# Attention with a 1x1 convolution: order of turns, projections and maxima in a two-bank PSUM ring, and a fifth score bank in the last pass

**Trace summary.** How to read it: one execution, slowest core, us unless ns; L and a number is a source line. 1 busy time by engine, 2 the same in 40 slices (tenths; PEclk the granted TensorE clock), 3 DMA queues, 4 the chain that set the end, 5 groups by cost and what they waited for, 6 DMA issues and landing times.

```text
span 440.5 us, 10771 instructions; the slowest of 8 cores (439.0 to 440.5 us)
## 1 busy us (share of the span) xinstructions
PE 407.9 (93%) x3368; PEld 253.0 (57%) x3368; DVE 332.5 (75%) x570; ACT 313.7 (71%) x619; POOL 127.3 (29%) x124
## 2 busy tenths in 40 slices
PE   7999899998988999899989999899999998999996
PEld 6654556664554565555645665466555665555665
DVE  5959889987776887778867887688777887654555
ACT  4856688787874776667757777477766776678883
POOL 5523745410533332112221231223211322123220
PEclk9999999999999999999999999999999999999997
DMA  7701020000000020002000200002000300020011
GB/s 194 233 12 44 1 73 28 14 2 14 1 1 1 25 64 1 2 0 86 1 2 2 58 28 2 1 11 76 1 1 1 86 2 0 1 74 2 14 59 37
DMA packets 11217, 13.87 MB, mean 31 GB/s; under 512 B 3961, under 2 KB 5977, under 8 KB 11165
## 3 DMA queue, kind: packets, MB, share of 16 engines
q1 hardware_dynamic: 10977, 13.01, 10.4%
q10 hardware_dynamic: 188, 0.19, 0.2%
HBM read 7.81 MB, written 3.15 MB: 25 GB/s over the span
## 4 chain that ended last, share of the span: by engine, by line
PE 72%; DVE 14%; issue 7%; ACT 4%; DMA 2%; SPq 0%; DVEq 0%; ACTq 0%
PE acc_bank L799 24%; PE m_bank L652 11%; PE s_bank L751 8%; PE s_bank L753 7%; PE s_bank L764 7%; DVE part_max L1147 6%; DVE p_lo L1262 4%; PE y_bank L753 2%; PE y_bank L751 2%; ACT s_bank L1054 2%; DVE x_part_max L1175 2%; DMA x_stage<-x_parts 1%; PE m_bank L843 1%; PE s_bank L742 1%; PE s_bank L786 1%
## 5 line engine op out<-in xcount | busy, mean ns | idle before, releaser
L1147 DVE TENSOR_REDUCE part_max<-m_bank 128x1 f32<-128x512 f32 x256 | 169.6, 684 | 55.4 <-PE m_bank L652 54.9
L1046 ACT ACTIVATE p_hi<-s_bank 128x512 f16<-128x512 f32 x200 | 119.0, 595 | 94.3 <-PE s_bank L764 82.6
L799 PE MATMUL acc_bank<-v_ops,p_hi 128*128 128x193 f16 x1024 | 157.6, 247 | 0.1
L799 PE MATMUL acc_bank<-v_ops,p_lo 128*128 128x97 f16 x1024 | 149.0, 207 | 0.0
L1262 DVE TENSOR_TENSOR p_lo<-s_bank,p_hi 128x512 f16<-128x512 f32 x192 | 127.4, 684 | 23.2 <-ACT s_bank L1054 23.2
L545 POOL TENSOR_TENSOR p_lo<-x_stage,p_hi 128x512 f16<-128x512 f32 x63 | 72.7, 1155 | 241.9 <-ACT x_stage L1054 194.7
L1054 ACT ACTIVATE s_bank<-s_bank 128x512 f32<-128x512 f32 x192 | 115.1, 599 | 0.0
L799 PEld LDWEIGHTS acc_bank<-v_ops,p_lo 128*128 128x128 f16 x1024 | 97.8, 97 | 29.1 <-issue 21.6
L799 PEld LDWEIGHTS acc_bank<-v_ops,p_hi 128*128 128x128 f16 x1024 | 100.0, 98 | 23.1 <-issue 3.6
L652 PE MATMUL m_bank<-q_hi,k_hi 96*128 96x512 f16 x256 | 97.3, 381 | 5.4 <-DVE part_max L1147 5.2
L751 PE MATMUL s_bank<-k_hi,q_lo 128*128 128x512 f16 x168 | 63.8, 380 | 1.4 <-DMA k_lo<-max_rows 1.1
(11 more groups left out here) (181 smaller groups left out, 375.9 us busy)
## 6 DMA issues: line engine op xcount, KB each, us to landing
x_stage<-x_parts SPq DMA_DIRECT2D x16, 256.0 KB, 7.4
x_stage<-x SPq DMA_DIRECT2D x8, 384.0 KB, 3.6
y<-x_stage SPq DMA_DIRECT2D x14, 192.0 KB, 2.4
v_all<-q_hi SPq DMA_DIRECT2D x4, 136.0 KB
v_all<-k_hi SPq DMA_DIRECT2D x14, 34.0 KB
y<-x_stage SPq DMA_DIRECT2D x4, 96.0 KB, 1.8
q_lo<-q_hi SPq DMA_DIRECT2D x2, 128.0 KB
q_hi<-q_hi SPq DMA_DIRECT2D x2, 120.0 KB
```

The costliest lines, as they stand in the source:

```text
L799: last = nc.tensor.matmul(acc_bank[s // 2][:, a:a + width], parts[:, g % P_RING, k], v_ops[:, t, 0:width], start=(starts and s % 2 == 0 an ...
L1046: nc.scalar.activation(p_hi[:, g % P_RING, :], s, ACT.Exp, bias=P_SHIFT, scale=exp_scale)
L1147: nc.vector.tensor_reduce(part_max[:, kt, qb:qb + 1], m_of("max", number)[:, :], axis=AX.X, op=ALU.max).then_inc(max_taken, 1)
```

**Timings so far.**

- time, median of 3 runs: 441.66 us (441.05 to 441.68)
- span of the profiled execution, slowest core: 440.5 us (other cores from 439.0 us)
- TensorE matmuls busy: 407.9 us, 93%
- VectorE busy: 332.5 us, 75%
- ScalarE busy: 313.7 us, 71%
- GpSimd busy: 127.3 us, 29%
- chain that ended last: TensorE 72%, VectorE 14%, issue 7%, ScalarE 4%, DMA 2%
- granted TensorE clock, mean of each core: 0.994 to 1.000 of full speed

**Computes.**

```python
t = jnp.einsum('bchw,oc->bohw', x, Wt) + bt[None, :, None, None]     # x: (8, 192, 64, 64), 96 channels each of Q, V, K
Qf, Vf, Kf = (part.reshape(B, 96, 4096) for part in (Q, V, K))
score = jnp.einsum('bcq,bck->bqk', Qf, Kf) / 96 ** 0.5
index = jax.nn.softmax(score, axis=1)                                # over q, for each k
out = jnp.einsum('bcq,bqk->bck', Vf, index).reshape(B, 96, H, W)
out = jnp.einsum('bchw,oc->bohw', out, Wd) + bd[None, :, None, None]
return out + x
```

**Modification.** In passes 3 to 8 the turn (four 3) and the projections (fours 4 and 5) are issued between the third and the fourth maximum product of their four, on TensorE and in the order of uses of the two banks; VectorE adds the residual of a projection ahead of the fourth maximum. The last pass has no maxima: its turn and projections use `m_bank[0]`, and `m_bank[1]` takes the scores of every eighth tile, so that the scores have five banks there. The splits of k3 and k4 on ScalarE and the high part of the output weights move to later tiles of pass 3.

```diff
-    WD_AT = (3, 9)
+    WD_AT = (3, 13)
     RAW_HI_AT = {...
-                 (3, 1): ("k", 3), (3, 5): ("k", 4)}
+                 (3, 9): ("k", 3), (3, 17): ("k", 4)}
     RAW_COPY_AT = {...
-                   (2, 8): ("k", 2), (3, 2): ("k", 3), (3, 6): ("k", 4)}
+                   (2, 8): ("k", 2), (3, 10): ("k", 3), (3, 18): ("k", 4)}
...
     for p in range(FIRST, LAST_PASS + 1):
         for b in range(FOURS):
-            M_USES += [("max", MAX_BASE[of] + n) for of, n in maxima_of_four(p, b)]
-            if b == TURN_FOUR:
+            maxima = [("max", MAX_BASE[of] + n) for of, n in maxima_of_four(p, b)]
+            M_USES += maxima[:-1]
+            if b == TURN_FOUR and p < LAST_PASS:
                 M_USES.append(("turn", p - FIRST))
-            if b in PROJECT_FOURS:
+            if b in PROJECT_FOURS and p < LAST_PASS:
                 M_USES.append(("project", HALVES * (p - FIRST) + PROJECT_FOURS.index(b)))
+            M_USES += maxima[-1:]
...
         def s_of(g):
+            if g >= BASE[LAST_PASS] and (g - BASE[LAST_PASS]) % (2 * FOUR) == 2 * FOUR - 1:
+                return m_bank[1]
             return s_bank[g % S_RING] if g < BASE[FIRST] else later_s_bank[(g - BASE[FIRST]) % FOUR]
 
         def m_of(*use):
-            return m_bank[M_USE_AT[use] % M_RING]
+            return m_bank[M_USE_AT[use] % M_RING] if use in M_USE_AT else m_bank[0]
 
         def wait_m_free(eng, *use):
+            if use not in M_USE_AT:
+                eng.wait_ge(max_taken, MAXES * CHUNKS)
+                eng.wait_ge(y_done, use[1] if use[0] == "project" else HALVES * use[1])
+                return
...
         def wait_later_s_free(eng, g):
             at = g - BASE[FIRST]
-            if at == FOUR - 1:
+            of_last = g - BASE[LAST_PASS]
+            if of_last == 2 * FOUR - 1:
+                eng.wait_ge(max_taken, MAXES * CHUNKS)
+                eng.wait_ge(y_done, HALVES * (CHUNKS - 2))
+            elif of_last >= 2 * FOUR and of_last % FOUR == FOUR - 1:
+                wait_s_free(eng, g - 2 * FOUR)
+            elif at == FOUR - 1:
...
# TensorE, one four of tiles
-                    for n, g in enumerate(sums):
-                        add_pv(g)
-                        for of, i in due[n:n + 1]:
+                    for n in range(FOUR):
+                        for g in sums[n:n + 1]:
+                            add_pv(g)
+                        for of, i in due[n:n + 1][:FOUR - 1 - n]:
                             max_product(of, i)
...
-                    for of, i in due[len(sums):]:
-                        max_product(of, i)
                     if b == TURN_FOUR:
                         turn_att(p - FIRST)
                     if b in PROJECT_FOURS:
                         project(p - FIRST, PROJECT_FOURS.index(b))
+                    for of, i in due[FOUR - 1:]:
+                        max_product(of, i)
...
# VectorE, the end of the same four
-                    for of, n in due[2:]:
+                    for of, n in due[2:3]:
+                        take_max(of, n)
+                    if b in PROJECT_FOURS:
+                        add_x(p - FIRST, PROJECT_FOURS.index(b))
+                    for of, n in due[3:]:
                         take_max(of, n)
                     if b == TURN_FOUR:
                         turned_att_lo(p - FIRST)
-                    if b in PROJECT_FOURS:
-                        add_x(p - FIRST, PROJECT_FOURS.index(b))
```

**After the run.** The edit saved 1.6% of the run time.

The changed kernel takes 434.06 us (median of 4 runs, 433.54 to 435.25), the kernel before 441.65 us in the same comparison. The ratio of the means is 0.9835, with a 95% interval of 0.9812 to 0.9858. By the medians it is 7.6 us faster, inside the range of 429.5 to 436.5 and 1.7 us above the forecast of 432.4. If "faster" is to mean at least 2%, the result is "same", to which the prediction gave only 0.04.

What follows compares the result with a forecast made beforehand. The prediction took TensorE to set the pace, stopping mainly before turns and projections for VectorE's maximum reads. It summed 8.2 us from the order and 1 us from the other two parts to 9.2 us: 432.4 us, range 429.5 to 436.5.

Steps and rivals of the forecast that it cites:

- Main cause: From pass four, TensorE waits for VectorE's maximum reads: 9.8 us before projections, 4.9 us before turns, in six passes.
- the waits would not go whole: VectorE reads the third maximum at the same time as before; the fourth maximum product now waits for that read.
- The price of each: Each projection four ends 0.54 us earlier, each turn four 0.28 us: 1.36 us per pass, 8.2 us for six passes.
- The 1 us for the fifth bank and the later splits: Both together gain 1 us of TensorE's 1.5 us waits for ScalarE's exponentials, about half in the fourth pass, half in the last.
- a return: Part of the 1.5 us of third-score waits comes back at the new places, so only 1 us is counted.
- the moved work adds no wait: The moved split and later output-weight scaling stand several fours ahead of their readers, so should add no wait.
- The sum: All parts together gain 9.2 us: 8.2 us from the order, 1 us from fifth bank and splits.
- The way to the other side: VectorE, 75% busy, holds low parts back 0.7 us in each of 18 fours: about 445 us; slower given 0.04.

**Why the prediction was right in its main cause, and what it mis-sized.**

**Main cause.** In each of passes 3 to 8 of the kernel before, TensorE stopped three times for 0.8 us, ahead of the turn and of the two halves of the output projection, until VectorE had read the third maximum. The change fills a part of that stop with the turn or the projection, and lets the fourth maximum product wait instead. With this order alone the kernel took 434.31 us (ratio to before 0.982, 0.980 to 0.984), as fast within the noise as with the whole change (434.06 us, ratio 0.9835, 0.9812 to 0.9858).

**That the waits would not go whole.** The prediction said that VectorE reads the third maximum no earlier, so that the fourth maximum product waits in place of the turn or projection. This held: the read began 0.37 us after the start of the matmul that follows the value products, in the kernel before and in the changed one. Ahead of turns and projections 14.7 us of waits fell to 0.2 us, and 6.9 us of new waits appeared ahead of the maximum products (1.1 us before, 8.0 us after). Who counts the 14.7 us as the gain is wrong by almost a factor of two.

**The price of each, 0.54 us a projection and 0.28 us a turn.** This held to about 0.01 us: the fours with a projection went from 7.08 to 6.54 us and those with a turn from 6.82 to 6.55 us. The rule of the prediction was: the work that fits into the wait (0.75 us and 0.49 us, start to start) less the issue of the product that now stands behind the wait (0.21 us). With the turns alone moved the fours with a turn became shorter by the same 0.27 us and the others by nothing, 1.6 us in all; a gain in proportion to the waits would have been 2.7 us. The durations were taken from one start to the next. The Trainium skill, page "TensorE: Matmul & The Clock Gate", section "Step-by-step: what each phase is for", gives about 216 ns between matmuls of 512 columns at the full clock. The trace agrees: 0.22 us from one score matmul to the next, at a granted clock of 1.00, which is 2.4 GHz; each is listed with 0.38 us.

**The 1 us for the fifth bank and the later splits.** This is the term that was mis-sized: with these two alone the kernel took 441.67 us against 442.03 us (ratio 0.999, 0.998 to 1.000), and the trace has 0.14 us for the splits and 0.17 us for the bank, 0.3 us in place of 1 us.
- The splits did take waits of 0.84 us away from the second and third four of pass 3. They gave 0.70 us back in the next two fours. The split of k3 came right ahead of the turn four, where TensorE's third scores now waited 0.3 us for ScalarE's exponentials. The split of k4 went into a projection four, just where ScalarE's exponentials, VectorE's low part and the read of the third maximum form the chain that TensorE waits for: the wait there grew from 0.8 to 1.1 us. The prediction allowed for a return, but not for this much, and it took it that the moved work adds no wait, as its readers come several fours later. It did add waits, not at its own readers but at those of the exponentials queued behind it on ScalarE.
- The fifth bank serves only the fourth tile of every other four. The third tile's bank is needed again as soon as before, and VectorE frees it hardly earlier. In the last pass TensorE's waits for ScalarE fell from 0.8 to 0.4 us and those for VectorE rose from 0.3 to 0.6 us (core 3 in both traces).

**The sum.** From the start of pass 3 on, the trace of the changed kernel is 8.1 us shorter (338.3 and 330.2 us, medians of the cores): 8.1 us by the order, 0.14 us by the splits, 0.17 us by the bank, less 0.3 us at the start of the last pass. There TensorE waits for the row of maxima: up to 1.6 us for the transfer, where it was up to 1.2 us. VectorE had the row ready at the same point of the pass (7.7 us after the start of four 6), but the second of the two transfers held SyncE's queue for 0.6 to 1.5 us, depending on the core, where it was 0.6 us on all cores before. This comes with the new order in the projection fours: with the order alone that transfer took 0.6 to 1.4 us, with the turns alone moved, or with the bank and the splits alone, 0.6 us on all cores. By what path the order acts on it stays open. The 0.7 us missing at the splits and the bank, these 0.3 us and 0.1 us of rounding at the order are what lies between the forecast of 9.2 us and the 8.1 us of the trace. The medians of the slowest core differ by 7.6 us; the cores began pass 3 between 100.7 and 101.8 us in both traces, which is scatter enough for the rest.

**The way to the other side.** The prediction feared that VectorE, busy 75%, would hold up the low parts because the fourth maximum reaches it later. Nothing of it came: in passes 4 to 8 TensorE's trace lists no wait for a low part, before or after. With VectorE reading the third maximum ahead of the third tile's low part in the turn and projection fours, 0.6 us earlier and with its work unchanged, the changed kernel fell by another 9.1 us to 424.96 us. So VectorE's order bounds these fours, not its load.

**What to carry to other kernels.**

When an engine in program order waits for a buffer, look for work behind the wait that does not need that buffer, and size the gain as the smaller of wait and work, start to start, less what now stands behind the wait (in both places here the work was the smaller). Then follow the wait to its source: here swapping two instructions of the reader, so that the buffer with a waiting customer is read first, was worth 9.1 us on top of the 8.1 us of reordering the waiting engine. What the swap gives with the old order was not tried. Extra work of a helper engine belongs in stages where it is off the chain; moved into a stage that waits for that engine, most of what it saved came back.

**What the hardware showed that was not expected.**

A wait of TensorE cost more than the idle time listed ahead of it. In the projection fours 0.29 us were listed, and the four became 0.42 us shorter when the wait was taken away, by letting VectorE read the third maximum first. The last matmul of the projection (line 860) and the maximum product behind it, in the changed kernel:

```profile
177.36 0.40 PE L860 MATMUL m_bank<-att_lo,wd_hi 97*96 97x512 f32 x1
178.05 0.38 PE L667 MATMUL m_bank<-q_hi,k_hi 96*128 96x512 f16 x1 [0.29 <-DVE part_max L1163]
```

The same two, and the turn (line 847) with the maximum product behind it, with the read first:

```profile
176.05 0.40 PE L860 MATMUL m_bank<-att_lo,wd_hi 97*96 97x512 f32 x1
...
176.29 0.41 PE L667 MATMUL m_bank<-q_hi,k_hi 96*128 96x512 f16 x1
```

```profile
169.59 0.65 PE L847 MATMUL m_bank<-ident,att 128*97 128x128 f32 x4
...
170.19 0.38 PE L667 MATMUL m_bank<-q_hi,k_hi 96*128 96x512 f16 x1
```

From start to start it is 0.69 us with the wait and 0.24 us without, although the matmul is listed with 0.40 us each time. The overlap of 0.16 us is lost in a wait and is not in the idle column; 0.03 us of it goes again at the next matmul, which starts 0.24 us later instead of 0.21 us. At the turn the listed overlap is only 0.05 us (169.59 + 0.65 - 170.19), and 0.60 us went where 0.55 us were listed. The Trainium skill, page "Perfetto Trace Analysis", section "Tensor Engine Instruction (MATMUL, LD_WEIGHTS)", says that the end of a TensorE instruction is estimated by the profiler and not observed. The trace fits that, but whether the overlap is real or lies in the listed ends, no run here shows. Over 18 waits the difference between what went and what was listed is 12 x 0.13 + 6 x 0.05 = 1.9 us, a fifth of what the swap brought.
